# Capsule routing: the bias leaves the capsule matmuls, and VectorE adds it while it takes the capsules to SBUF

### Which function is being tuned?

```python
u = item_emb @ s_w + s_b                      # seq 512 x 200, table 12500 x 128, s_w 128 x 512, s_b 512
u = u.reshape(b, s, K, HIDDEN).transpose(0, 2, 1, 3)          # K = 4 capsules
m = (seq != 0)[:, None, :]
capsule_b = zeros((b, K, s))
for _ in range(3):
    capsule_b = where(m == 0, -10000.0, capsule_b)
    c = softmax(capsule_b, axis=1)                            # over the 4 capsules
    sv = einsum('bks,bksd->bkd', c, u)
    v = squash(sv)                                            # n2 / (1 + n2) * s / n
    capsule_b = capsule_b + einsum('bksd,bkd->bks', u, v)
att = einsum('bd,bkd->bk', emb[seq[:, -1]], v)
final = einsum('bk,bkd->bd', softmax(att), v)
score = final @ emb_table.T                                   # 512 x 12500
```

### What was edited?

- The matmuls of `share_bias` and `share_masked` on the capsules' tile go. `share` takes their place: the coefficients times a column of ones, four matmuls of one column, the sum of coefficients of each capsule row. The masked positions' own sum is computed once, before the loop.
- `evacuate` on VectorE reads the capsules' PSUM tile, adds bias times that sum and writes fp32 to SBUF (`caps`). `square`, `bias_dot`, `match` and `gain` read it there. The copy `high` on ScalarE and one of the two subtractions of `mid` on VectorE go; parts are read as the high halves of fp32 words.
- The masked row's part of the sums is written once into a third part of the sums' PSUM tile, so `sum` adds three parts (128x384) and not two, and one small add for the share follows it. For step 0 it opens the accumulation of `first`.
- In the last step `capsules` has 128 columns instead of 256.
- `row0` comes as 128 columns on all partitions (it was one), `bias_gram` has 256 columns (it had 1024), and `ORDER_TEXT` is a new order. In it `low` of a step stands ahead of `one_plus`, and `sum:0.2` ahead of `total:1.0`, `invert:1.0`, `coefs:1.0` and `coef_low:1.0`.

```diff
 # VectorE
-    nc.vector.reduce_sum(..., sums_ps[g].rearrange("d (i m k) -> d m k i", i=C_PARTS, k=K), axis=AX)
+    nc.vector.reduce_sum(..., sums_ps[g].rearrange("d (i m k) -> d m k i", i=C_PARTS + 1, k=K), axis=AX)
+    nc.vector.tensor_tensor(share[g][:, :], share_ps[g], masked_share[g][:, :], ALU.add).then_inc(share_read[g], 1)
-elif stage == "mid":
-    dve.wait_ge(proj_high_ready[g], i + 1)
-    nc.vector.tensor_tensor(proj_rest[g][:, :], proj_ps[g], proj_parts[g][:, 0, :], ALU.subtract
-    nc.vector.tensor_tensor(proj_parts[g][:, 1, :], proj_ps[g], proj_parts[g][:, 0, :], ALU.subtract
-    nc.vector.scalar_tensor_tensor(products[g][:, :], caps_ps[g], 1.0, bias_rows, ALU.mult, ALU.mult,
+elif stage == "evacuate":
+    dve.wait_ge(capsules_ready[g], i + 1)
...
+    here = 2 * D if i < STEPS - 1 else D
+    nc.vector.scalar_tensor_tensor(caps[g][:, :, :].rearrange("p i d -> p (i d)")[:, 0:here], bias_gram[:, 0:here], share[g][:, 0:1],
+                                   both_ps[g][:, 0:here], ALU.mult, ALU.add).then_inc(caps_ready[g], 1)
+elif stage == "rest":
+    dve.wait_ge(caps_ready[g], i + 1)
+    nc.vector.tensor_tensor(caps[g][:, 2, :], caps[g][:, 1, :], high_half(caps[g][:, 1, :]), ALU.subtract
+elif stage == "low":
+    dve.wait_ge(proj_rest_ready[g], i + 1)
+    nc.vector.tensor_tensor(caps[g][:, 3, :], caps[g][:, 2, :], high_half(caps[g][:, 2, :]), ALU.subtract
+elif stage == "bias_dot":
+    dve.wait_ge(caps_ready[g], i + 1)
+    nc.vector.scalar_tensor_tensor(products[g][:, :], caps[g][:, 0, :], 1.0, bias_rows, ALU.mult, ALU.mult,
 # ScalarE
-elif stage == "high":
-    act.wait_ge(capsules_ready[g], i + 1)
-    nc.scalar.copy(proj_parts[g][:, 0, :], proj_ps[g]).then_inc(proj_high_ready[g], 1)
 elif stage == "square":
-    act.wait_ge(bias_dot_ready[g], i + 1)
+    act.wait_ge(caps_ready[g], i + 1)
-    nc.scalar.activation(squares[g][:, :], caps_ps[g], ACT.Square, accum_out=s["square_sum"]
+    nc.scalar.activation(squares[g][:, :], caps[g][:, 0, :], ACT.Square, accum_out=s["square_sum"]
 # TensorE, before the loop
-pe.wait_ge(grams_copied, 4)
-for i in range(2):
-    mm(logits_ps[i][0:1, :], row0, w_gram[:, 2 * i:2 * i + 2, :]..., True, False)
-    mm(logits_ps[i][0:1, :], ident[0:1, 0:1], bias_gram[0:1, 2 * i:2 * i + 2, :]..., False, True)
+for g in range(GROUPS):
+    users = masked_coef[0:1, g * GROUP_USERS:(g + 1) * GROUP_USERS]
+    mm(masked_ps[g], row0[0:1, :], users.unsqueeze(2).to_broadcast([1, GROUP_USERS, K]), True, True)
+    mm(first_ps[g], row0[0:1, :], users, True, False)
 # TensorE, in the loop
-elif stage == "share_masked":
-    ...
-    masked_share(g)
-elif stage == "share_bias":
-    ...
-    for k in range(K):
-        mm(both_ps[g][capsule(k), :], shares, bias_gram[:, k, :], False, False)
+elif stage == "share":
+    pe.wait_ge(coef_ready[g], i)
+    for k in range(K):
+        shares = coef[g][:, :].rearrange("p (m k) -> p k m", k=K)[:, k, :]
+        mm(share_ps[g][capsule(k), :], shares, one[:, :], True, True)
 elif stage == "capsules":
     pe.wait_ge(sums_ready[g], i + 1)
+    here = 2 * D if i < STEPS - 1 else D
     for k in range(K):
-        last = mm(both_ps[g][capsule(k), :], ..., w_gram[:, k, :], False, True)
+        last = mm(both_ps[g][capsule(k), 0:here], ..., w_gram[:, k, 0:here], True, True)
```

More of the change, by code:

```diff
@@ L73 @@
 GATHERS_IN_FLIGHT = 3
[L76 removed]
+PARAMS = {"w": K * D, "wT": K * D, "bias_all": K * D, "bias_rows": D, "bias_col": K, "row0": D}
 def constant_columns(users):
@@ L103 @@
 ORDER_TEXT = """
[L104 to L128, removed]
@@ L129 @@
-score_copy:1.5 score:1.0 score_copy:1.6 score_copy:1.0
+newest:0.0 newest_copy:0.0 split_low:0.0 turn:0.0 first:0.0 turn_copy_even:0.0 turn_copy_odd:0.0 split_low:0.1 turn:0.1
+first:0.1 turn_copy_even:0.1 turn_copy_odd:0.1 split_low:0.2 turn:0.2 first:0.2 turn_copy_even:0.2 turn_copy_odd:0.2
+split_low:0.3 first:0.3 first:0.4 turn:0.3 sum:0.0 capsules:0.0 turn_copy_even:0.3 split_low:0.4 turn:0.4 evacuate:0.0
+rest:0.0 square:0.0 low:0.0 log:0.0 bias_dot:0.0 turn_back:0.0 length:0.0 turn_copy_odd:0.4 spread_bias:0.0
@@ new lines @@
+back_copy:0.0 one_plus:0.0 denominator:0.0 project:0.0 inverse:0.0 factor:0.0 spread_factor:0.0 add_parts:0.0 scale:0.0
+peak:0.0 split_low:1.0 shift:0.0 first:1.0 exp:0.0 turn:1.0 total:0.0 invert:0.0 coefs:0.0 turn_copy_even:1.0
+turn_copy_odd:1.0 share:0.1 coef_low:0.0 routes:0.0 sum:0.1 split_low:1.1 capsules:0.1 turn:1.1 evacuate:0.1 rest:0.1
+square:0.1 low:0.1 log:0.1 one_plus:0.1 turn_back:0.1 turn_copy_even:1.1 turn_copy_odd:1.1 first:1.1 back_copy:0.1
+bias_dot:0.1 length:0.1 spread_bias:0.1 denominator:0.1 inverse:0.1 factor:0.1 spread_factor:0.1 project:0.1
@@ new lines @@
+split_low:1.2 turn:1.2 split_low:1.3 add_parts:0.1 scale:0.1 first:1.3 turn_copy_even:1.2 turn_copy_odd:1.2 first:1.2
+accumulate:0.1 first:1.4 split_low:1.4 peak:0.1 turn:1.3 sum:1.0 shift:0.1 capsules:1.0 turn_copy_even:1.3 exp:0.1
+turn:1.4 evacuate:1.0 bias_dot:1.0 square:1.0 rest:1.0 spread_bias:1.0 log:1.0 low:1.0 length:1.0 one_plus:1.0
+turn_back:1.0 denominator:1.0 inverse:1.0 factor:1.0 back_copy:1.0 turn_copy_odd:1.4 spread_factor:1.0 total:0.1
+project:1.0 invert:0.1 coefs:0.1 coef_low:0.1 share:0.2 add_parts:1.0 routes:0.1 scale:1.0 peak:1.0 shift:1.0 sum:0.2
@@ new lines @@
+exp:1.0 total:1.0 capsules:0.2 invert:1.0 coefs:1.0 coef_low:1.0 share:1.1 evacuate:0.2 routes:1.0 match:0.2 square:0.2
+log:0.2 one_plus:0.2 length:0.2 sum:1.1 denominator:0.2 capsules:1.1 inverse:0.2 factor:0.2 attend:0.2 match_sum:0.2
+evacuate:1.1 rest:1.1 square:1.1 low:1.1 log:1.1 bias_dot:1.1 turn_back:1.1 length:1.1 one_plus:1.1 spread_bias:1.1
+denominator:1.1 back_copy:1.1 inverse:1.1 factor:1.1 least:0.2 project:1.1 attention:0.2 gain:0.2 spread_factor:1.1
+add_parts:1.1 final:0.2 scale:1.1 accumulate:1.1 final_copy:0.2 peak:1.1 score:0.2 shift:1.1 exp:1.1 total:1.1
@@ new lines @@
+score:0.0 score_copy:0.2 invert:1.1 coefs:1.1 score_copy:0.0 coef_low:1.1 share:1.2 routes:1.1 score:0.1 sum:1.2
+capsules:1.2 score_copy:0.1 score:0.4 evacuate:1.2 match:1.2 square:1.2 log:1.2 one_plus:1.2 score:0.5 length:1.2
+score_copy:0.4 denominator:1.2 inverse:1.2 factor:1.2 score:0.3 attend:1.2 score_copy:0.5 match_sum:1.2 score_copy:0.3
+score:0.6 least:1.2 attention:1.2 score_copy:0.6 gain:1.2 final:1.2 final_copy:1.2 score:1.3 score:1.1 score_copy:1.3
+score:1.6 score_copy:1.1 score:1.5 score_copy:1.6 score:1.0 score_copy:1.5 score:1.4 score_copy:1.0 score:1.2
@@ L130 @@
+score_copy:1.4 score_copy:1.2
 """
@@ L180, in capsule_routing @@
         w_gram = sb("w_gram", [P, K, 2 * D])
-        bias_gram = sb("bias_gram", [P, K, 2 * D])
-        masked_gram = sb("masked_gram", [1, K, 2 * D])
+        bias_gram = sb("bias_gram", [P, 2 * D])
+        one = sb("one", [P, 1])
         wrap = sb("wrap", [P, PART_SEQ])
@@ L220, in capsule_routing @@
         small = per_group("small", [P, 16])
-        proj_parts = per_group("proj_parts", [P, X_PARTS, D], BF16)
-        proj_rest = per_group("proj_rest", [P, D])
+        caps = per_group("caps", [P, 1 + X_PARTS, D])
+        share = per_group("share", [P, 1])
+        masked_share = per_group("masked_share", [P, 1])
         projT = per_group("projT", [P, X_PARTS, COLS], BF16)
@@ L282, in capsule_routing @@
         TURN_WORDS = X_PARTS * COLS // 2
-        sums_ps = [t[:, 0:C_PARTS * COLS] for t in sums_banks]
+        sums_ps = [t[:, 0:(C_PARTS + 1) * COLS] for t in sums_banks]
+        masked_ps = [t[:, C_PARTS * COLS:(C_PARTS + 1) * COLS] for t in sums_banks]
         first_ps = [t[:, 0:GROUP_USERS] for t in sums_banks]
@@ L287, in capsule_routing @@
         final_ps = [t[:, 0:GROUP_USERS] for t in sums_banks]
-        caps_ps = [t[:, 0:D] for t in capsules_banks]
-        proj_ps = [t[:, D:2 * D] for t in capsules_banks]
+        share_ps = [t[:, (C_PARTS + 1) * COLS:(C_PARTS + 1) * COLS + 1] for t in sums_banks]
+        masked_share_ps = [t[:, (C_PARTS + 1) * COLS + 1:(C_PARTS + 1) * COLS + 2] for t in sums_banks]
         factor_ps = [t[:, 2 * D:2 * D + COLS] for t in capsules_banks]
@@ L525, in _ @@
             act.wait_ge(gram_ready, 2)
-            nc.scalar.activation(bias_gram[:, :, D:], logits_ps[1][:, :].rearrange("d (k e) -> d k e", k=K), ACT.Copy,
-                                 scale=down).then_inc(grams_copied, 1)
+            nc.scalar.activation(bias_gram[:, D:], logits_ps[1][:, 0:D], ACT.Copy, scale=down).then_inc(grams_copied, 1)
             for stage, g, i in ORDER:
                 s = scalars(g)
[L531 to L536, removed]
+                if stage == "turn_copy_even":
                     for pair in PAIRS[i]:
@@ L631, in _ @@
             nc.vector.memset(tiny[:, :], TINY)
+            nc.vector.memset(one[:, :], 1.0).then_inc(one_ready, 1)
             nc.vector.memset(weight[:, :, :].rearrange("p g m -> p (g m)"), 0.0)
@@ L923, in _ @@
                 here = slice(k * D, (k + 1) * D)
```

(26 more changed lines are left out.)

60 lines of the change are left out of this document (25 added, 35 removed).

### What did one profiled run look like?

One profiled execution on the slowest core, in us unless ns is written; L12 is line 12 of the kernel. 1 busy time (PEld: TensorE's weight loads), 2 busy tenths in 40 slices (PEclk: granted clock), 3 DMA queues, 4 the chain that ended last, 5 costly groups with the idle time before them and its releaser, 6 DMA issues.

```text
span 120.2 us, 2626 instructions; the slowest of 8 cores (115.8 to 120.2 us)
## 1 busy us (share of the span) xinstructions
PE 78.0 (65%) x904; PEld 46.8 (39%) x904; DVE 43.6 (36%) x170; ACT 25.5 (21%) x78; POOL 48.3 (40%) x69
## 2 busy tenths in 40 slices
PE   0004997690503858596998898839969987669500
PEld 0004911150503627462678647713548242222000
DVE  1276040011212335176353677424572633304100
ACT  0243211210100223020040251011260416431300
POOL 0030666898889888899889200000000000000000
PEclk9999999855555555555555555555555799999965
DMA  2382971111110111101220499999600050445970
GB/s 55 80 260 48 269 199 31 41 42 44 42 44 23 46 44 44 49 22 44 49 45 23 113 245 225 301 300 325 233 0 5 11 216 5 155 153 203 193 144 11
DMA packets 6418, 13.17 MB, mean 110 GB/s; under 512 B 1264, under 2 KB 3056, under 8 KB 6400
## 3 DMA queue, kind: packets, MB, share of 16 engines
q1 hardware_dynamic: 5056, 9.65, 27.9%
q0 software_dynamic: 1056, 2.13, 6.9%
q10 hardware_dynamic: 288, 1.17, 3.2%
HBM read 9.75 MB, written 3.20 MB: 108 GB/s over the span
## 4 chain that ended last, share of the span: by engine, by line
POOL 29%; PE 25%; issue 19%; DVE 9%; DMA 8%; ACT 3%; DVEq 1%; SPq 0%; ACTq 0%; POOLq 0%
POOL exact L477 22%; POOL exact L472 7%; PE capsules_bank L901 7%; PE turned L901 7%; PE sums_bank L901 6%; DMA exact<-in_table,index 5%; PE logits_ps L901 5%; DMA seq<-in_seq 3%; DVE top L658 1%; DVE keys L660 1%; PE sums_bank L1011 1%; ACT squares L562 1%; ACT outst L592 1%; SPq L438 0%; DVE exact L701 0%
## 5 line engine op out<-in xcount | busy, mean ns | idle before, releaser
L477 POOL DMA_INDIRECT exact<-in_table,index x32 | 34.1, 1066 | 10.0 <-issue 5.5
L701 DVE TENSOR_TENSOR exact<-exact 128x512 f32<-128x512 f32 (+1 forms) x10 | 6.0, 595 | 22.6 <-POOL exact L472 22.6
L472 POOL TENSOR_TENSOR exact<-exact 128x128 f32<-128x128 f32 x32 | 13.0, 408 | 2.4 <-DMA exact<-in_table,index 1.8
L901 PE MATMUL turned<-tableT_sb,final 128*32 128x448 f32 (+1 forms) x112 | 13.2, 578 | 0.7 <-ACT final L586 0.6
L901 PE MATMUL sums_bank<-even_coef,exact 128*128 128x2 bf16 (+1 forms) x92 | 5.3, 182 | 11.8 <-DVE exact L701 11.1
L968 PE MATMUL turned<-ident,exact 128*128 128x128 bf16 x96 | 11.7, 309 | 1.3 <-DVE exact L701 1.3
L968 PEld LDWEIGHTS turned<-ident,exact 128*128 128x128 bf16 x96 | 9.5, 142 | 4.8 <-issue 4.6
L901 PEld LDWEIGHTS sums_bank<-even_coef,exact 128*128 128x128 bf16 (+1 forms) x92 | 4.9, 124 | 13.0 <-issue 13.0
L901 PE MATMUL logits_ps<-projT,partsT 128*128 128x24 bf16 x192 | 9.0, 218 | 0.6 <-ACT projT L572 0.6
L901 PEld LDWEIGHTS logits_ps<-projT,partsT 128*128 128x128 bf16 x192 | 8.7, 121 | 1.2 <-issue 1.1
L542 ACT COPY partsT<-turned 128x384 f32<-128x384 f32 x8 | 3.8, 473 | 20.7 <-PE turned L968 20.7
(11 more groups left out here) (116 smaller groups left out, 92.4 us busy)
## 6 DMA issues: line engine op xcount, KB each, us to landing
tableT_sb<-in_tableT SPq DMA_DIRECT2D x20, 312.5 KB, 7.8
scores<-outst SPq DMA_DIRECT2D x12, 224.0 KB, 3.1
params<-in_params ACTq DMA_DIRECT2D x1, 834.5 KB, 5.3
exact<-in_table,index POOLq DMA_INDIRECT x32, 2.7
scores<-outst SPq DMA_DIRECT2D x2, 218.5 KB, 3.7
consts<-in_consts ACTq DMA_DIRECT2D x1, 306.0 KB, 3.1
seq<-in_seq SPq DMA_DIRECT2D x2, 25.0 KB, 3.2
newest<-in_table,newest_index POOLq DMA_INDIRECT x1, 3.4
```

What stands on the lines that cost most here:

```text
L472: nc.gpsimd.tensor_tensor(exact[:, n, 1, :], exact[:, n, 0, :], high_half(exact[:, n, 0, :]), ALU.subtract).then_inc(rest_ready, 1)
L477: nc.gpsimd.indirect_dma_start(out=exact[:, n, 0, :], out_offset=None, in_=table, in_offset=bass.IndirectOffsetOnAxis(ap=index[:, g, t:t + ...
L701: nc.vector.tensor_tensor(exact[:, here, 2, :], exact[:, here, 1, :], high_half(exact[:, here, 1, :]), ALU.subtract).then_inc(low_ready, 1)
L901: return nc.tensor.matmul(out_, lhsT, rhs, start=start, stop=stop, skip_group_check=True)
```

### How long did it take before?

| | before |
|---|---|
| median of 3 runs | 121.62 us |
| the profiled execution | 121.84 us, span 120.2 us on the slowest core |
| PE | 78.0 us busy (65%), 904 matmuls |
| DVE | 43.6 us (36%) |
| ACT | 25.5 us (21%) |
| POOL | 48.3 us (40%), from 18 us to 66 us |
| masked matmuls, x48 | 5.6 us busy |
| bias matmuls, x16 with `even_coef` and x32 with `coef` | 403/620/635 ns and 379/634/643 ns (min, median, max) |

### What did the forecast say?

The prediction took GpSimd's gathers and splits to bound the kernel until 66.2 us, then dependent routing to about 107 us. Terms of 0.5 + 0.8 + 0.6 - 0.4 + 0.3 - 0.1 = 1.7 us gave 119.9 us, range 118.0 to 121.5.

### Did it help?

Run time went up by 2.4%.

The kernel after takes 125.86 us, median of 4 runs (123.92 to 127.03), against 121.53 us (121.43 to 122.14) for the kernel before on the same chip: ratio 1.0236, 95% interval 1.0159 to 1.0313. It is slower. The prediction was 119.9 us, 118.0 to 121.5. The two medians alone would make it 1.036.

What follows compares the result with a forecast made beforehand.

Steps and rivals of the forecast that it cites:

- TensorE work that goes before the end of the gathers brings nothing: Until 66.2 us: GpSimd's gathers and splits bound the kernel, so TensorE work removed before then brings nothing.
- The pause of TensorE: TensorE's 2.57 us pause while the table loads: may swallow the 0.8 us, move or shrink; most of the range.
- The single terms of the saving: Dependent routing from 66.2 to about 107 us: 0.5 + 0.8 + 0.6 - 0.4 + 0.3 - 0.1 = 1.7 us.
- the turn of the projection (`turn_back`) in group 1's step 0: Group 1, step 0: the low part, begun at 72.16 us behind other VectorE work, was to come 0.8 us earlier.
- From the sums to `turn_back` in step 1: Step 1: the turn_back of 88.97 us was to come about 0.6 us earlier.
- From the sums of group 0's last step to the `routes` burst behind its capsule matmuls: Tail: about 2.5 of the 3.04 us block goes, but routes need the coefficients' low part; 0.5 us counted.
- The sum of three parts: VectorE's sum of 0.43 us was estimated at 0.57 us with three parts; 0.1 us lost to longer sums.
- the evacuation: In group 1's step 0, one evacuation of some 0.4 us; in step 2, 0.4 us with its handoff.
- The last step: Step 2: the square at 100.13 us waits for an evacuation, plus 0.4 us; the capsule matmuls give back 0.3 us.
- The other side that was named: All three steps: VectorE becomes everyone's queue, the pause grows by a microsecond, 122.5 us; slower by over 0.5%: 0.10.
- The first theories: Follow-up theory, routes burst: packed short matmuls end late without long ones as a pause; slowest core 125 to about 120 us.

### Why was the prediction wrong?

The kernel after is 1.6 to 3.1% slower than before, where 1.7 us less had been forecast. The main cause is a place in the order of VectorE's work that the prediction passed over. TensorE sends its products to VectorE in bursts of 48 short matmuls, while GpSimd's gathers of embedding rows run. On one die of a chip, never on both, the sums of such a burst reach VectorE late: below, the wait is the time from the end of the burst's last matmul record to the start of the VectorE operation that reads it. In the new order the two 0.69 us splits of gathered rows no longer run just ahead of a gather beside these bursts; VectorE stands idle, the gathers run on at full pace, and the wait after the `routes` burst of group 0 for step 1 grows from 0.9 and 1.0 us to 3.7 and 4.5 us on the two odd cores of that die. These two then end the kernel: 125.0 and 124.8 us, while the other die, with the same instructions, ends at 114.6 to 115.6. With both splits put back where they had been, and nothing else, the waits were 0.60 to 0.69 us, no core took over 118.9 us, and the kernel took 120.5 us in its one undisturbed execution, against 125.1 to 128.7 us for the changed kernel on the same chip. In the three others, in which two neighbouring cores took 138 to 151 us, the cores of the late die that were not hit took 118.3 to 119.4. With the second split alone put back, five of nine executions took 120.5 to 122.7 us, the best four of them 1.0% under the kernel before (0.5 to 1.5%): without the late sums the change does save something, where 1.4% (1.7 of 121.6 us) had been forecast.

| kernel | a gather of 1.46 us beside the burst | wait after it, four cores of the late die, us |
|---|---|---|
| before | on all four | 0.25, 0.91, 0.22, 1.00 |
| before, split moved behind the sums | on none | 2.38, 4.53, 1.60, 3.18 |
| before, without 8 long matmuls | on all four | 0.81, 0.89, 0.74, 0.85 |
| after | on none | 1.33, 3.71, 0.58, 4.52 |
| after, again on another chip | on none | 0.57, 3.67, 1.31, 2.38 (the burst drawn out to 3.8) |
| after, four long matmuls behind the share | on none | 0.88, 4.00, 1.64, 2.43 |
| after, four long matmuls ahead of the share | on none | 1.32, 0.19 (the burst drawn out to 4.6), 1.32, 3.58 |
| after, project burst moved | on none | 1.32, 3.66, 1.27, 4.55 |
| after, second split put back | on 4, 6, 7, not on 5 | 0.63, 3.69, 0.58, 0.66 |
| after, both splits put back | on all four | 0.60, 0.62, 0.64, 0.69 |
| after, no gather in flight | none | 0.11, 0.11, 0.11, 0.11 |

All 15 cores with a lengthened gather beside the burst waited 1.0 us or less; of the 25 without, while gathers ran, four did, one of them behind a burst drawn out to 4.6 us. That the held gather is what keeps the wait short, and not the order as such, rests on two things: with no gather in flight there is no lateness, and on the one core where the split stood ahead of the sums but missed its gather the wait was 3.69 us.

Why a gather becomes longer: the split is an fp32 operation of two inputs in SBUF and took 0.69 us. Started 0.05 us ahead of a gather, it made it 1.46 us instead of 0.95; started 0.12 us after it, it left it at 0.95. The Trainium skill, SBUF — State Buffer, section "SBUF: two separate sides", says that a VectorE operation with two SBUF inputs and a GpSimd operation that reads SBUF take a shared pair of ports as an "exclusive lock, not a bandwidth split", for the whole operation and whichever starts first. The trace agrees: the gather is held when the split is first, and not when it is second, and it then ends 0.82 us after the split's end (58.73 and 59.55 us on core 1 before).

Step by step:

- **"TensorE work that goes before the end of the gathers brings nothing": this is the step that failed.** It put at nothing all that changes before 66 us, since on the slowest core before, core 4, the gathers bound the work until then. It does not follow that nothing before 66 us can cost. On core 1 the routing of group 0 had 52.3, 59.8 and 67.6 us for its three reductions before, and 53.1, 63.7 and 72.8 us after: 5.2 us lost, though GpSimd's last work on gathered rows ended 0.8 us earlier (68.9 and 68.0 us).
- **Part of the late sums' cost lies in the new kernel.** In the kernel before, with the one split moved behind the sums, the wait was up to 4.5 us, and its two odd late cores took 2.7 and 1.8 us longer than before on the same chip; the kernel only 0.5%, as other cores had been nearly as slow. From the late sums to the next logits' sum such a core needed 6.6 to 6.7 us, where core 1 before needed 7.8: there VectorE read the logits 1.3 us after their burst, since it split gathered rows first, and here 0.1 us after it. So 1.2 us of the wait were taken up by slack. The changed kernel's odd late cores need 9.1 and 8.6 us there. Part of that is again order: the burst of 48 projection matmuls stood behind the squash factor's two matmuls and began at 70.4 us, 1.6 us after its operand was ready at 68.8; with it moved ahead, the stretch took 7.2 and 7.4 us on the two odd cores, though the whole time did not clearly follow.
- **The pause of TensorE, left open by the forecast to swallow 0.8 us, move or shrink, came later and on the wrong cores.** It was 2.57 us on core 4 before and 0.34 after, a gain; but 0.38 us on core 1 before and 2.58 after, a loss. It adds 2.2 us to core 1, which was already late, and no run took it away by itself.
- **The single terms of the saving were sized fairly, on the die that is not late; its whole gain was not.** From the start of the capsule matmuls to the turn of the projection (`turn_back`) in group 1's step 0: 3.8 us before, 3.0 after, 0.8 as forecast. From the sums to `turn_back` in step 1: 3.9 to 3.4 us, 0.5 for the forecast 0.6. From the sums of group 0's last step to the `routes` burst behind its capsule matmuls: 2.9 to 2.4 us, 0.4 for the forecast 0.5. The sum of three parts took 0.56 us (0.57 estimated), the evacuation 0.48 us at 256 columns. But core 4 went from 120.2 to 115.0 us, 5.2 us for a forecast of 1.7: the rest is mostly the 2.2 us of the pause and the gathers below.
- **The last step was mis-sized.** From sums to square 1.3 us became 2.6, a loss of 1.3 where I had 0.1. The evacuation with its handoff is only part: eight score matmuls of 1.72 us now stand between the last burst and the capsule matmuls, which begin at 94.18 us with the sums done at 93.42.
- **Not foreseen as a gain:** GpSimd is done at 64.7 instead of 67.5 us on core 4. 1.0 us of these 2.8 is that fewer gathers are held by VectorE; 1.7 us were there at GpSimd's first work on gathered rows, at 16.96 instead of 18.62 us, which the change doesn't explain. (The 66 us of the forecast is not yet GpSimd's end: one more operation of 0.40 us starts at 67.08.)
- **The other side that was named, VectorE as the queue for all, did not come true.** VectorE is 37% busy, after 36%. On the late cores it is the engine that waits: 5.3 and 4.6 us in two waits on core 1.
- **The first theories fell.** Four long fp32 matmuls put back behind or ahead of the share's left the time at 125.8 us and the waits at up to 4.0 us; the old kernel without them kept its waits under 0.9 us.

### What carries over to other kernels?

A new order is a change of its own: compare for each engine what runs beside what, also in the stretch that another engine bounds, and on every core and die, not on the slowest core alone. Where the time is that of the slowest of eight cores, compare the spans core by core: a loss of 2.7 us on one core showed as 0.5% of the kernel while others were nearly as slow. If an engine idles behind a late semaphore, work that stood behind that wait can be worth more ahead of it, even when it isn't needed so soon. Read a wait that is late on one die and not on the other as a disturbance, and ask what paces the disturber.

### What did the runs show of the hardware?

- In each profile taken, on one die and never on both, the semaphore of a 48-matmul burst comes late while gathers run: up to 4.55 us after the last record, 0.1 us once no gather is in flight, with odd cores mostly later than even ones. On six odd cores the burst itself is drawn out in the records, from 1.4 to between 2.5 and 4.6 us: groups of four or five matmuls with 0.5 us between them. How the gathers hold the sums back is not shown. On the cores of that die part of the records of landing DMAs is missing as well (774 to 955 of them a core, 1131 to 1137 on the other die), and whether an execution without the profiler is the same can't be told from these runs, as every time comes with its spans.
- A gather that starts while a 128x512 split runs on VectorE ends 0.82 to 0.84 us after the split's end: so did all 373 of them in ten of the eleven traces, for 1.22 to 1.47 us instead of 0.95. The 0.28 us of `coef_low` does the same in small, 1.05 us. Of 61 gathers in which a split started up to 0.9 us after them, 60 took 0.95 or 0.96 us, and the other had `coef_low` ahead.
- The pause of TensorE at 75 to 90 us stands beside a 16,384-byte transfer of the instruction queue while the table loads: on core 1 after, it starts at 84.7 us and takes 0.96, with the pause from 84.36 to 86.95; on core 4 before, at 77.7 us and 1.2, with the pause from 77.54. The Trainium skill, Runtime: NRT & Kernel Launch, section "Instruction fetch mechanics", has the instructions come in blocks of 16 KiB by a queue of the sequencer, at a cost that is mostly hidden. The size agrees; here the pause is up to 3.1 us beside a table load. That the fetch makes the pause was not tried.
- The profile's granted clock of the kernel after shows the full level on seven cores (0.97 to 1.00 in the mean), with matmul durations of the half level: eight capsule matmuls of 256 columns take 1.08 us on core 4, whose clock shows full, and on core 6, whose clock shows 0.50 from 70 to 90 us. A clock row is worth checking against a duration.
